# Graph attention visits: the fourth chunk's weighting moves from ScalarE into VectorE's instruction

### What is the reference?

```python
xp = (x @ W).reshape(n, N_HEADS, HEAD_DIM)              # 4 heads of 64
a_src = jnp.einsum('nhc,hc->nh', xp, att_src)
a_dst = jnp.einsum('nhc,hc->nh', xp, att_dst)
e = jax.nn.leaky_relu(a_src[src] + a_dst[dst], NEG_SLOPE)
e_max = jax.ops.segment_max(e, dst, num_segments=n)
e_exp = jnp.exp(e - e_max[dst])
denom = jax.ops.segment_sum(e_exp, dst, num_segments=n)
alpha = e_exp / denom[dst]
out = jax.ops.segment_sum(alpha[:, :, None] * xp[src], dst, num_segments=n)
...
x = x + relu(out) + mix(layernorm(x))
x = x + ffn(layernorm(x))
```

### Which lines change?

VectorE's multiply of a visit takes all four chunks (1040 elements a partition) and not three (780); ScalarE's four small activations a visit for the fourth chunk go away, with the counter `ya_d` and all waits on it.

```diff
-        YV = CH - 1
...
                             pool.wait_ge(y_d, free)
-                            pool.wait_ge(ya_d, free)
...
-                        act.wait_ge(w_d, ONE + n(1) + 1)
-                        act.wait_ge(py_d, ONE + seen(n(1)) + max(v - 1, 0))
-                        for h in range(HEADS):
-                            at = slice(h * HC, (h + 1) * HC)
-                            mul = act.activation(y[v % 2][:, YV, at],
-                                                 xg[:, bass.ds(slot[v], 1), YV, at].rearrange("p o c -> p (o c)"), ACT.Copy,
-                                                 scale=w[:, v * CH + YV, h:h + 1])
-                        mul.then_inc(ya_d, 1)
...
                         for j in range(CH):
-                            if j == YV:
-                                pe.wait_ge(ya_d, ONE + seen(n(1)) + (v + 1))
                             mm = pe.matmul(ps_y[v % 2][:, 0:RW], hotw[v % 2][:, j, :], y[v % 2][:, j, :],
...
-                            dve.tensor_tensor(y[v % 2][:, 0:YV].rearrange("p j (h c) -> p j h c", c=HC),
-                                              xg[:, bass.ds(slot[v], 1), 0:YV, 0:RW].rearrange("p o j (h c) -> p (o j) h c", c=HC),
-                                              bc(w_v[:, v * CH:v * CH + YV, :], 3, HC), ALU.mult).then_inc(y_d, 1)
+                            dve.tensor_tensor(y[v % 2][:].rearrange("p j (h c) -> p j h c", c=HC),
+                                              xg[:, bass.ds(slot[v], 1), :, 0:RW].rearrange("p o j (h c) -> p (o j) h c", c=HC),
+                                              bc(w_v[:, v * CH:(v + 1) * CH, :], 3, HC), ALU.mult).then_inc(y_d, 1)
```

More of the change, by code:

```diff
@@ L618 @@
     running_max state_saved old_shifted old_done fold_z fold_leaky fold_arg fold_done hot_turned hot_t_done looked_up score_z score_leaky score_less
-    score_capped weights_done values_copied q_turned q_squared q_fourth mix_products mix_copied hot_widened y_done_act max_joined tail_first tail_second
+    score_capped weights_done values_copied q_turned q_squared q_fourth mix_products mix_copied hot_widened max_joined tail_first tail_second
     tail_third pair_parts max_shifted max_leaky y_done y_summed acc_scaled acc_done asrc_packed iota_set weights_spread fold_spread groups_landed
@@ L683, in attend @@
          saved, old1, old_d, z_d, lk_d, fa_d, fo_d, ho_d, ht_d, look_d, s1_d, s2_d, s3_d, s4_d, w_d,
-         vo_d, qt_d, q2_d, q4_d, mix_d, mixc_d, hotw_d, ya_d, msum_d, tp1_d, tp2_d, tp3_d, pp_d, z1_d, lk1_d,
+         vo_d, qt_d, q2_d, q4_d, mix_d, mixc_d, hotw_d, msum_d, tp1_d, tp2_d, tp3_d, pp_d, z1_d, lk1_d,
          y_d, py_d, sc_d, acc_d, as_d, iota_d, wv_d, fov_d, landed,
@@ L814, in body @@
                         sp.wait_ge(y_d, ONE + FREE * SV)
-                        sp.wait_ge(ya_d, ONE + FREE * SV)
                         sp.dma_start(K.t7, dr["mix"][0:IN_, :].rearrange("(j p) c -> p j c", p=P)).then_inc(first_in, 16)
```

### What does the profiler show before the change?

One profiled execution on the slowest core, in us unless ns is written; L12 is line 12 of the kernel. 1 busy time (PEld: TensorE's weight loads), 2 busy tenths in 40 slices (PEclk: granted clock), 3 DMA queues, 4 the chain that ended last, 5 costly groups with the idle time before them and its releaser, 6 DMA issues. The chain is left out here.

```text
span 3171.6 us, 61855 instructions
## 1 busy us (share of the span) xinstructions
PE 2795.3 (88%) x18584; PEld 2137.3 (67%) x18584; DVE 2263.0 (71%) x6615; ACT 1528.7 (48%) x4018; POOL 1496.8 (47%) x1580
## 2 busy tenths in 40 slices
PE   7787787888878998889887888879999999999999
PEld 6676566766667787778776777765666666666665
DVE  7487677877878777778788888885766665656633
ACT  3365455555555566556565655653333333333332
POOL 0777777777777777777777777720000000000000
PEclk9688788888878899998888887889999999999999
DMA  9544444444444555555544444433011010101000
GB/s 306 145 121 124 121 124 121 125 122 124 121 116 130 139 141 134 137 136 143 132 123 130 122 123 128 121 101 113 8 40 36 12 35 12 35 12 35 12 12 12
DMA packets 208686, 315.91 MB, mean 100 GB/s; under 512 B 84449, under 2 KB 142818, under 8 KB 208226
## 3 DMA queue, kind: packets, MB, share of 16 engines
q0 software_dynamic: 75360, 212.42, 25.7%
q1 hardware_dynamic: 125250, 92.39, 9.7%
q10 hardware_dynamic: 7744, 7.15, 0.7%
HBM read 279.46 MB, written 26.86 MB: 97 GB/s over the span
## 5 line engine op out<-in xcount | busy, mean ns | idle before, releaser
L755 POOL DMA_INDIRECT xg<-edge_table,idx x1564 | 1491.3, 954 | 521.5 <-issue 495.3
L1059 PE MATMUL ps_y<-y,hotw 128*128 128x260 f32 x3512 | 860.9, 407 | 68.9 <-issue 66.9
L1059 PEld LDWEIGHTS ps_y<-y,hotw 128*128 128x128 f32 x3512 | 691.5, 204 | 216.3 <-issue 80.2
L1809 DVE SCALAR_TENSOR_TENSOR xg<-ps_ye,wts,xg 128x256 f32<-128x256 f32 x392 | 189.6, 484 | 400.8 <-PE ps_ye L1599 400.6
L911 ACT ACTIVATE y<-xg,w 128x65 f32 x1756 | 463.3, 337 | 7.2
L1291 DVE TENSOR_TENSOR y<-xg,ps_v 128x780 f32<-128x780 f32 x439 | 417.1, 961 | 8.9 <-DVE ps_v L1284 0.5
L1642 ACT ACTIVATE tables<-ps_h,bnb,bns 128x448 f32<-128x448 f32 x224 | 162.1, 724 | 494.9 <-PE ps_h L1589 494.9
L970 ACT CAST hotw<-hot 128x512 f32<-128x512 bf16 x439 | 266.6, 622 | 245.8 <-PE ps_y L1059 243.1
L1599 PE MATMUL ps_ye<-wo,xg 128*128 128x256 f32 x1568 | 352.7, 382 | 0.7 <-DVE xg L1809 0.7
L1589 PE MATMUL ps_h<-xg,w 128*128 128x448 f32 x896 | 348.3, 542 | 1.0 <-issue 0.5
L1589 PE MATMUL ps_h<-tables,w 128*128 128x448 f32 x896 | 345.9, 539 | 0.0
(11 more groups left out here) (283 smaller groups left out, 3118.6 us busy)
## 6 DMA issues: line engine op xcount, KB each, us to landing
xg<-edge_table,idx POOLq DMA_INDIRECT x1564
mix_rows<-kk SPq DMA_DIRECT2D x49, 257.0 KB
xg<-mix_rows SPq DMA_DIRECT2D x7, 1799.0 KB, 7.9
xb<-in_xt SPq DMA_DIRECT2D x50, 128.0 KB
xnk<-in_x SPq DMA_DIRECT2D x50, 128.0 KB
x<-in_x SPq DMA_DIRECT2D x7, 896.0 KB, 11.9
xt<-in_xt SPq DMA_DIRECT2D x7, 896.0 KB, 13.2
xb<-in_xt SPq DMA_DIRECT2D x24, 256.0 KB
```

The lines of the kernel that those rows point to most:

```text
L755: pool.indirect_dma_start(xg[:, q * OCT + u, j, :], None, dr["table"], bass.IndirectOffsetOnAxis(ap=idx[o % IDX][:, c:c + 1], axis=0)).the ...
L1059: mm = pe.matmul(ps_y[v % 2][:, 0:RW], hotw[v % 2][:, j, :], y[v % 2][:, j, :], start=(j == 0), stop=(j == CH - 1))
L1809: dve.scalar_tensor_tensor(yb[q][:, j, :], ps_y[j % 2][:, 0:D], wts[q][:, j, e:e + 1], yb[q][:, j, :], ALU.mult, ALU.add).then_inc(S["expe ...
```

### How long did it take before?

| what | value |
|---|---|
| time, median of 3 runs | 3176.2 us (3174.3 to 3176.69) |
| the profiled execution's own time | 3173.53 us |
| its span | 3171.6 us |
| granted TensorE clock, mean of the span | 0.894 |
| TensorE (PE) busy | 2795.3 us |
| VectorE (DVE) busy | 2263.0 us |
| ScalarE (ACT) busy | 1528.7 us |
| GpSimd (POOL) busy | 1496.8 us |
| 1400 to 2000 us of the span: PE / DVE / ACT / POOL busy | 511.24 / 491.38 / 357.34 / 444.57 us |

### What did the forecast say?

GpSimd's gather chain was taken to bound the attention, its slack hiding most of VectorE's longer visits. 10 us coming through in the second half plus 4 us at the end made about 14 us: likeliest 3190 us, range 3177 to 3214 us.

### Did it help?

Slower: a run takes 0.55% more time than it did.

The changed kernel took 3191.66 us (median of 9 runs, 3185.73 to 3201.01), the kernel before 3176.26 us (10 runs, 3168.46 to 3178.97). The ratio is 1.0055, 95% interval 1.0043 to 1.0067: slower by 0.55%, about 15 to 17 us.

What follows compares the result with a forecast made beforehand.

Steps and rivals of the forecast that it cites:

- Gathers set the pace: Attention: 1564 gathers of 954 ns, about 0.30 us apart, some 1960 us unshortened; other engines wait, leaving 130 us of slack.
- The visit, 1.95 us in place of TensorE's pace: Attention visits: multiply 0.27 us longer, VectorE's round about 1.95 us against TensorE's 1.79 us, so VectorE paces them.
- 1.3 to 2.1 us more a step: Attention steps: longer visits add 1.3 to 2.1 us a step, about 1.7 us, none where TensorE's clock is lower.
- Where the slack ends: Second half, 34 steps: 58 us against 51.9 us of uneven slack; 10 us come through, 4 us at and after the end.
- ScalarE's relief gives nothing back: Attention visits: ScalarE's removed activations ended no wait of weight, so dropping them gives nothing back.
- The other side: Attention: TensorE's short spread pauses bring full clock more of the time, ending near 3165 us; chance of faster 0.08.

### Why was the prediction right, and where its sum was off?

**The cause.** VectorE's multiply became 0.27 us longer a visit (961 to 1231 ns), VectorE's round from add to add became 1.94 us where TensorE needs 1.75 us, and so VectorE paces the visits; this costs time only in the last 15 of 55 steps, where no wait for gathers takes it up. With the change in steps 40 to 54 alone the kernel took 3191.62 us, against 3171.04 us before on that chip; with the change in the other 40 steps alone it took 3172.79 us. With VectorE doing three chunks and nobody the fourth, it took 3170.31 us. Measured as a whole, the change took the kernel from 3176.26 to 3191.66 us.

**Gathers set the pace, and their slack takes up most of the price: right up to step 39, not after it.** VectorE's busy time up to step 39 rose by 84.6 us, and the stretch by 1.6 us. After it the gathers hold nothing back: the last one starts at 2087.4 us before and 2088.5 us in the changed kernel, and the last step's scan 22.2 us later than before. The prediction read the slack from ScalarE's waits, 130 us. The waiting that the longer visits could use is TensorE's, 109.3 us; up to step 39 it fell by 54.9 us, and ScalarE's only from 128.4 to 108.0 us.

**The visit, 1.95 us in place of TensorE's pace, from the multiply's 0.27 us more: right.** Measured 1.94 us and 0.27 us. The Trainium skill, "VectorE: DVE Perf Modes", in the section on the TRN2 errata, gives (N+151)/0.96 ns for an fp32 tensor_tensor add of N elements. By that, as an estimate, the multiply goes from 970 to 1241 ns, and the trace agrees within 1% (961 and 1231 ns), though here it is a multiply, with the weights read from PSUM as a broadcast.

**1.3 to 2.1 us more a step, 1.7 in the mean: at the lower end, and below it in places.** The trace has 1.37 us a step from step 39 to 53. Of that the visits have 1.1 to 1.2 us and the step's first part, where nothing was changed, 0.2 to 0.3 us; what lengthens the first part stays open. The seven intervals between eight visits, at 0.19 us, would make 1.3 us. One thing that keeps it down is the clock: at the beginning of the visits the granted clock can be 0.50, TensorE's 1.2 GHz, and there TensorE is slower than even the longer round. In step 51 of the kernel before, the first visit took 3.9 us (2015.05 to 2018.96) at 0.50, and at 1.00 a visit took 1.75 us:

```profile
core 0: us, PE busy (x) PEld busy (x) DVE busy (x) ACT busy (x) POOL busy (x), PEclk, DMA share, GB/s
2015.00:2017.00 2.00, 1.95 (x5) 1.60 (x6) 2.00 (x3) 0.66 (x3) 0.02 (x1) 0.50 0.32 99
...
2022.00:2031.00 9.00, 9.00 (x42) 7.42 (x42) 8.43 (x18) 8.34 (x33) 6.87 (x8) 1.00 0.41 107
```

In steps 22 to 38, TensorE's wait for the source terms fell from 26.6 to 14.6 us and a step grew by 0.14 us, some 0.85 us a step together, below the range; why was not isolated.

**Where the slack ends: the term that was mis-sized.** The prediction spread 51.9 us of slack over the last 34 steps, let 10 us of the price come through there, and 4 us at and after the end. In truth 50.0 of the 51.9 us lay ahead of step 39, and the 15 steps after it had 1.9 us. So steps 21 to 38 hid nearly all of their price and the next 15 none: 20.6 us in the trace for those 15, and 2.0 us after them, where the prediction had 14 us for both. The medians lie 15.4 us apart, near the 14 us, while the two traces lie 24.2 us apart, because one profiled execution was slow for its kernel and the other fast. With the change in steps 40 to 54 alone the medians lay 20.6 us apart. That the forecast came within 2 us of the median is thus in part luck. A cut of the second half at the place where the waits for gathers stop would have given 15 steps of 1.4 us, 21 us.

**ScalarE's relief gives nothing back: right.** With VectorE doing all four chunks and ScalarE's activations kept in vain the ratio to the kernel before was 1.0049, without them 1.0055; without them and without the longer multiply 0.9998.

**The other side, a higher granted clock from TensorE's shorter pauses: did not come.** From step 39 to 53 the granted clock was 0.83 both before and after, and over the span 0.894 and 0.890. TensorE's pauses were spread over the visits, and it was granted no more for that.

The Trainium skill, "Perfetto Trace Analysis", under "Identifying the Most-Contended Engine", takes the engine with the highest occupancy as the bottleneck, where TensorE is judged by its useful work against the peak (MFU) and the share of its weight loads. This case is a limit of that reading: up to step 39 the true limit, the gathers, shows as GpSimd at 1094.54 us busy of 1473.16, less than VectorE's 1142.26 (TensorE's weight loads: 1057.94), because the pause of 0.30 us after each gather isn't counted. VectorE could take 84.6 us more there for 1.6 us; in the next 15 steps, with VectorE at 84% of the time (421.97 of 505.11) and not 78%, 32.8 us more cost 20.6 us.

### What carries over to other kernels?

Slack is to be read per stretch, and the stretch is to be cut where the wait that gives it stops: the same 0.2 us a visit was free in 40 steps and cost its full price in 15. Read the slack at an engine that can use it up, here TensorE, and not at the one that the change relieves. Ask what sets the number of gathers a step (here the input, whose later blocks have fewer edges), and at which point of the run the step's own work passes them. Where two engines take turns over double buffers, compare their rounds, from an add to the next: moving 0.27 us onto the engine whose round was 0.1 us short of the other's made it the pace. ScalarE, which still waited 0.35 us a visit for TensorE with that work kept, was the better place for it.

### What did the hardware show beyond expectation?

The share of a step at the lower clock changes from step to step, with the same code. In the kernel before, steps of the last 15 took 32.0 to 35.5 us each; the step from 2032.61 to 2064.61 us had a granted clock of 0.89 and took 32.0 us, and the one before it 0.80 and 33.9 us. Single executions of one kernel differ by up to 15 us (3185.73 to 3201.01), as much as the change costs, so that only the medians of several runs tell it.
